# Moving the last batch's q and k work ahead of the expert tiles, in a two-layer attention and expert kernel

**Profiler page.** One profiled execution on the slowest core, in us unless ns is written; L12 is line 12 of the kernel. 1 busy time (PEld: TensorE's weight loads), 2 busy tenths in 40 slices (PEclk: granted clock), 3 DMA queues, 4 the chain that ended last, 5 costly groups with the idle time before them and its releaser, 6 DMA issues. The chain is left out here.

```text
span 399.1 us, 6430 instructions
## 1 busy us (share of the span) xinstructions
PE 328.3 (82%) x2204; PEld 232.8 (58%) x2204; DVE 252.8 (63%) x694; ACT 148.6 (37%) x274; POOL 121.1 (30%) x157
## 2 busy tenths in 40 slices
PE   1855888788989989989989978988898699989920
PEld 0834664478773678874678762467655365656510
DVE  5687656358989778989777981668715343462307
ACT  2621327426357424546424536413043123333300
POOL 3574152015603013704003713002207422333320
PEclk9995799989999999999999998999699989999985
DMA  8980039499874300066300065080316811211026
GB/s 236 379 240 16 0 104 293 108 287 261 324 118 83 88 4 2 2 110 104 87 5 2 0 95 118 2 316 28 92 40 105 156 52 52 77 52 55 27 73 242
DMA packets 35199, 44.23 MB, mean 111 GB/s; under 512 B 4573, under 2 KB 31663, under 8 KB 35040
## 3 DMA queue, kind: packets, MB, share of 16 engines
q1 hardware_dynamic: 31280, 36.16, 34.3%
q0 software_dynamic: 3200, 7.53, 7.1%
q10 hardware_dynamic: 688, 0.13, 0.3%
HBM read 19.19 MB, written 15.64 MB: 87 GB/s over the span
## 5 line engine op out<-in xcount | busy, mean ns | idle before, releaser
L454 POOL TENSOR_TENSOR h_lo<-arena,h_hi 128x512 fp32r<-128x512 f32 x16 | 21.4, 1342 | 110.2 <-ACT h_hi L1061 110.2
L1424 DVE TENSOR_REDUCE nm<-bank 128x2 f32<-128x512 f32 x64 | 40.5, 679 | 11.4 <-PE bank L642 11.3
L226 PE MATMUL bank<-t_hi,w_hi 128*128 128x256 f32 x120 | 39.4, 328 | 7.5 <-DVE t_lo L1354 3.0
L428 POOL DMA_INDIRECT ys_scratch<-q_hat,back x23 | 23.0, 998 | 64.5 <-ACT q_hat L1061 59.6
L1606 DVE TENSOR_TENSOR q_hat<-bank,q_hat 128x256 f32<-128x256 f32 x23 | 9.7, 423 | 45.7 <-ACT q_hat L1199 45.7
L226 PE MATMUL bank<-t_lo,w_hi 128*128 128x256 f32 x120 | 35.0, 291 | 0.0
L226 PE MATMUL bank<-t_hi,w_lo 128*128 128x256 f32 x120 | 34.8, 290 | 0.0
L1633 DVE TENSOR_TENSOR arena<-bank,c_decay 128x512 f32<-128x512 f32 x32 | 21.7, 689 | 18.3 <-PE bank L809 18.3
L226 PE MATMUL bank<-w_hi,h_hi 128*128 128x256 f32 x96 | 30.6, 319 | 1.3 <-DVE h_lo L1354 1.3
L226 PEld LDWEIGHTS bank<-t_hi,w_hi 128*128 128x128 f32 x120 | 24.4, 204 | 10.1 <-ACT ex L1075 3.6
L226 PE MATMUL bank<-w_lo,h_hi 128*128 128x256 f32 x96 | 28.5, 297 | 0.0
(11 more groups left out here) (232 smaller groups left out, 812.4 us busy)
## 6 DMA issues: line engine op xcount, KB each, us to landing
xs_scratch<-q_hat SPq DMA_DIRECT2D x9, 1028.0 KB, 13.6
ex<-in_experts SPq DMA_DIRECT2D x8, 768.0 KB, 10.4
q_hat<-qk_sp SPq DMA_DIRECT2D x42, 128.0 KB, 3.9
arena<-xs_scratch SPq DMA_DIRECT2D x23, 128.5 KB, 2.1
k_hat<-qk_sp SPq DMA_DIRECT2D x18, 128.0 KB
ex<-in_w SPq DMA_DIRECT2D x2, 1024.0 KB, 7.5
arena<-ys_scratch SPq DMA_DIRECT2D x4, 512.0 KB, 5.1
c_decay<-in_c_decay POOLq DMA_DIRECT2D x1, 1024.0 KB, 6.7
```

Of the source, the lines that this page charges most:

```text
L226: ins = pe.matmul(dst, lhs[a], rhs[b], start=first and i == 0, stop=last and i == 2, skip_group_check=True)
L428: pool.indirect_dma_start(ys_dram, bass.IndirectOffsetOnAxis(ap=back[:, k:k + 1], axis=0), y_sb[k % 2], None, bounds_check=2 * NTOK - 1, o ...
L454: pool.tensor_tensor(out=h_lo[:, i % 2, :], in0=hm[i % 2], in1=h_hi[:, i % 2, :].bitcast(F32), op=ALU.subtract).then_inc(S["h_lo"], 1)
L1424: dve.tensor_reduce(nm[:, :, slot(h):slot(h) + 1], bank[3 * (h % 2)][:].rearrange("p (j t) -> p j t", j=NJ), AX.X, ALU.max).then_inc(S["ma ...
```

**Timings so far.**

- time, median of 3: 399.91 us (398.95 to 403.92)
- profiled execution: time, span: 400.91 us, 399.1 us
- mean granted clock: 0.941
- PE busy: 328.3 us (82%)
- DVE busy: 252.8 us (63%)
- ACT busy: 148.6 us (37%)
- POOL busy: 121.1 us (30%)

**Task.**

```python
xn = layernorm(x)
# linear attention, 16 heads of 16, chunks of 128 tokens, decay per head
q, k = rotate(silu(xn @ Wq)), rotate(silu(xn @ Wk)); v = xn @ Wv
scores = einsum('bthd,bshd->bhts', q, k) * D            # D: causal decay
o_intra = einsum('bhts,bshd->bthd', scores, v)
o_inter = einsum('bthd,bhde->bthe', q * decay_q, S)
S_new = lam_C * S + einsum('bshd,bshe->bhde', k * decay_k, v)
g = (o_intra + o_inter) * sigmoid(xn @ Wg1 @ Wg2)
attn = (g * rsqrt(mean(g * g, per head) + eps) * norm_weight) @ Wo
# mixture of experts: 8 experts, the best 2 for each token, softmax weights
h = silu(xn @ wi_0[e]) * (xn @ wi_1[e]) * combine_w[e]
x = x + attn + sum_e(h @ wo[e])
```

**Change tried.** The transposes of the last batch's q and k (`b_turn_qk`), the copies that follow (`b_features`), the first two steps of the split (`b_parts`) and the tanh of the gate are placed ahead of the loop over the tiles. The tanh gets buffers of its own (`tg_late`, in `narrow` and `bo_b`), and ScalarE does a one-column Silu after it. The stacking DMAs of the last batch are issued by SyncE ahead of the tile loads 5, 6 and 7, where GpSimd issued them after the scatters 0, 1 and 2. State, scores, intra and the turn back come two tiles sooner (the inter step two on TensorE and ScalarE too); the squares, the root and the norm take tiles 11, 12 and 13, where all stood at 13. The short matmuls that only keep TensorE busy (`fill`) ahead of the tiles are 6, 7 and 6, where they were 7 and 8.

```diff
@@ SyncE
             for k in range(TILES):
+                if XS <= k < XS + 3:
+                    stacked1(B, k - XS)
                 tile_in(k, first_rows[k] if k < XS else tile_rows(k))
@@ GpSimd
-            def last_stacked(s):
...
                 tile_scatter(k)
-                if k < 3:
-                    last_stacked(k)
@@ TensorE
-                if n == 0 and b == B - 1:
-                    pe.wait_ge(S["last_in"], 2 * QK_IN)
-                elif n == 0:
+                if n == 0:
                     pe.wait_ge(S["q1_in"], (b + 1) * QK_IN)
                     pe.wait_ge(S["k1_in"], (b + 1) * QK_IN)
...
             b_narrow(last)
+            b_gate(last)
+            fill(bank[2], 6)
             b_turn_cat(last - 1, bank[4], cat_late)
-            b_gate(last)
             fill(bank[2], 7)
             b_project(last - 1, bank[4])
+            b_turn_qk(last)
             pe.wait_ge(S["rows"], 1)
-            fill(bank[2], 8)
+            fill(bank[2], 6)
...
-                if 6 <= k < 11:
-                    b_step(last, 2 * (k - 6))
+                if 4 <= k < 9:
+                    b_step(last, 2 * (k - 4))
...
-                if k == 0:
-                    b_turn_qk(last)
-                if k == 2:
+                if k == 1:
                     pe.wait_ge(S["tg"], B)
                     b_state(last)
-                if k == 5:
+                if k == 3:
                     b_inter(last)
-                if 6 <= k < 11:
-                    b_step(last, 2 * (k - 6) + 1)
-                if k == 12:
+                if 4 <= k < 9:
+                    b_step(last, 2 * (k - 4) + 1)
+                if k == 10:
                     b_turn_back(last)
@@ ScalarE
+            def last_gate():
+                act.wait_ge(S["gate_ps"], B)
+                act.wait_ge(S["x_bo"], B)
+                for j in range(NJ):
+                    last = act.activation(tg_late[j], bank[7][:, j * D:(j + 1) * D], ACT.Tanh, scale=0.5)
+                last.then_inc(S["tg"], 1)
+                act.activation(spare[:], nw_c[:, 0:1], ACT.Silu)
...
             b_qkv(last)
+            b_tanh(last)
+            last_gate()
             b_project(last - 1, bank[4])
             tile_turned(0)
             tile_turned(1)
+            b_features(last)
             for k in range(TILES + 2):
...
-                if k == 1:
-                    b_features(last)
-                if k == 2:
-                    b_tanh(last)
-                    b_gate(last)
-                if k == 5:
+                if k == 3:
                     b_inter(last)
+                if k == 6:
+                    b_chunk(last, 0)
                 if k == 8:
-                    b_chunk(last, 0)
-                if k == 10:
                     b_chunk(last, 1)
@@ VectorE
             b_residual(last - 1, bank[4])
+            b_parts(last, 0)
+            b_parts(last, 1)
             for k in range(TILES + 1):
                 if k < TILES:
                     tile_gated(k)
-                if 2 <= k < 5:
-                    b_parts(last, k - 2)
-                if k == 5:
+                if k == 0:
+                    b_parts(last, 2)
+                if k == 2:
                     b_state(last)
-                if 6 <= k < 10:
-                    b_decay(last, 2 * (k - 6), 2 * (k - 6) + 1)
+                if 4 <= k < 8:
+                    b_decay(last, 2 * (k - 4), 2 * (k - 4) + 1)
...
+                if k == 9:
+                    b_sigmoid(last, tg_late)
                 if k == 10:
-                    b_sigmoid(last)
-                if k == 12:
-                    b_gated(last)
-                if k == 13:
+                    b_gated(last, o_sb1, tg_late)
+                if k == 11:
                     b_squares(last)
                     b_mean_squares(last)
+                if k == 12:
                     rsqrt(0, NJ * H, B + 4)
+                if k == 13:
                     b_gated_norm(last)
```

More of the change, by code:

```diff
@@ L123, in build @@
         tick = sb("tick", [P, 1])
+        spare = sb("spare", [P, 1])
         stats = sb("stats", [P, B * NJ, 6])
@@ L193, in build @@
         osb1 = [b1[:, 512:1024], c1[:, 512:1024]]
-        tg = c1[:, 0:512]
+        tg = [c1[:, 0:D], c1[:, D:2 * D]]
+        tg_late = [narrow[:, 0:D], bo_b[:]]
         half = q_hat[:].rearrange("p h t -> p (h t)").bitcast(F32)
@@ L1145, in b_gate @@
                 act.wait_ge(S["kd"], b + 1)
-                act.activation(tg, bank[7][:], ACT.Tanh, scale=0.5).then_inc(S["tg"], 1)
+                act.activation(c1[:, 0:512], bank[7][:], ACT.Tanh, scale=0.5).then_inc(S["tg"], 1)
+            def last_gate():
[5 more added lines that the diff above has]
+                act.activation(spare[:], nw_c[:, 0:1], ACT.Silu)
             def b_tanh(b):
@@ L1634, in b_decay, with b_sigmoid, b_gated @@
                        consts["decay"][:, four * 4:(four + 1) * 4, :], ALU.mult).then_inc(S["sc"], 1)
-            def b_sigmoid(b):
+            def b_sigmoid(b, tg=tg):
                 dve.wait_ge(S["tg"], b + 1)
-                ts(tg, tg, 0.5, 0.5, ALU.mult, ALU.add).then_inc(S["gate"], 1)
-            def b_gated(b, o_sb=o_sb1):
+                for j in range(NJ):
+                    last = ts(tg[j], tg[j], 0.5, 0.5, ALU.mult, ALU.add)
+                last.then_inc(S["gate"], 1)
+            def b_gated(b, o_sb=o_sb1, tg=tg):
                 it = b + 1
@@ L1650, in b_gated @@
                     if j == 0:
-                        tt(o_j, o, tg[:, 0:D].rearrange("p (h e) -> p h e", h=H), ALU.mult).then_inc(S["gated"], 1)
+                        tt(o_j, o, tg[0].rearrange("p (h e) -> p h e", h=H), ALU.mult).then_inc(S["gated"], 1)
                     else:
@@ L1654, in b_gated @@
                 dve.wait_ge(S["o1_sum"], it)
-                tt(o_sb[:, D:2 * D], o_sb[:, D:2 * D], tg[:, D:2 * D], ALU.mult).then_inc(S["gated"], 1)
+                tt(o_sb[:, D:2 * D], o_sb[:, D:2 * D], tg[1], ALU.mult).then_inc(S["gated"], 1)
             def b_squares(b, o_sb=o_sb1):
@@ L1822, in _ @@
                     tile_gated(k)
-                if 2 <= k < 5:
-                    b_parts(last, k - 2)
-                if k == 5:
+                if k == 0:
+                    b_parts(last, 2)
+                if k == 2:
                     b_state(last)
-                if 6 <= k < 10:
-                    b_decay(last, 2 * (k - 6), 2 * (k - 6) + 1)
+                if 4 <= k < 8:
+                    b_decay(last, 2 * (k - 4), 2 * (k - 4) + 1)
                 if k >= 1:
                     tile_turned_back(k - 1)
-                if 6 <= k < 10:
-                    b_decay(last, 2 * (k - 6) + 1, 2 * (k - 6) + 2)
+                if 4 <= k < 8:
+                    b_decay(last, 2 * (k - 4) + 1, 2 * (k - 4) + 2)
+                if k == 9:
+                    b_sigmoid(last, tg_late)
                 if k == 10:
-                    b_sigmoid(last)
-                if k == 12:
-                    b_gated(last)
-                if k == 13:
+                    b_gated(last, o_sb1, tg_late)
+                if k == 11:
                     b_squares(last)
                     b_mean_squares(last)
+                if k == 12:
                     rsqrt(0, NJ * H, B + 4)
+                if k == 13:
                     b_gated_norm(last)
```

**Predicted.** TensorE was taken to bound the expert tiles, with a fixed tail of gather and eight sums. About 8 us removed less 4 us given back is a net gain of about 4 us: 396.0 us, range 392.5 to 399.5.

**Effect.** Change in run time: +0.59%.

The changed kernel takes 402.23 us (median; 399.11 to 406.55) against 400.06 us for the kernel before in the same set of runs: ratio 1.0059, interval 1.0035 to 1.0083. It is slower by 2.2 us where 4 us less were forecast. The execution of 406.55 us fell in a slower state, which the ratios leave out. The profiled execution has a span of 403.0 us; its time, 404.8 us, is 2.6 us above the median.

The account below looks back on a forecast made before the run.

Parts of the forecast that it names:

- A net gain of 4 us from the moved work: Last batch's work moved ahead of or among the expert tiles: about 8 us of waits removed, 4 us given back.
- the new idle time for the rotation sum: Ahead of the tiles: new transposes need the rotation sum, ending at 287.5 us; TensorE idles until then, no size given.
- the wait at the first score: Last batch's first score, at 317.38 us: 2.9 us idle for late stacked q and k, plus 1.7 us slow clock, removed.
- The norm over three tiles: Root steps of the norm, 352 to 356 us: TensorE 1.25 us idle, 0.9 us of it expected back.
- the 1.1 us wait for the tanh: The state step among the expert tiles waits 1.1 us for the tanh; counted as removed.
- the transposes between the tiles: Eight transposes of q and k leave the tile loop; 1.04 us counted as removed.
- 1 to 1.5 us back to DMA: Twelve stacked copies share SyncE's queue with tile loads; a tile load or the first score may wait 1 to 1.5 us.
- The first gated product: ScalarE's four copies and two VectorE steps delay it to near 297.2 us; TensorE waits some 2 us, perhaps 0.5 us clock.
- The danger that was named: Tile loads queued behind the stacks and the held first product drop the clock twice, outweighing the old waits: 402 us.

**Why the forecast was wrong.**

The forecast was 396.0 us from 399.9, 1% less; measured was 0.6% more. The main cause of the measured outcome is the place of a new one-column tile. Allocated between others, it moves by 32 bytes in each partition the tiles that the stacking DMAs of all four batches read and write, and each packet of these copies takes longer. The kernel before with this allocation and nothing else took 403.7 against 398.07 us (ratio 1.0131). The change with the tile allocated last took 394.84 us (ratio 0.9898).

- **The step that failed: the rest of the kernel, its DMA times included, would stay as it was.** The forecast added up waits of the last 110 us alone and put the new tile at nothing. In the two profiles the changed kernel reached that stretch 5.1 us late (267.78 against 262.71 us at the last first-layer residual, the addition of the last batch's feed-forward to x); four traces with this shift reach it between 262.94 and 267.78 us, 265.4 on average, two without it at 261.2 on average, so the figure of one pair is in part chance. With only the five stacking tiles shifted the kernel before took 403.55 us, ratio 1.0136. With the allocation added to the kernel before, the packets of the stacking copies took 108.2 ns on average instead of 89.6, and the hardware queue 146.9 us per DMA engine instead of 136.9, for the same packets and bytes.
- **How a slower DMA becomes time.** With the allocation added to the kernel before, TensorE waited 11.3 us in all for copies into the operands of the scores instead of 6.1 us: 5.2 us more, and the kernel lost 5.2 us by the ratio. Of this 1.6 us are at the first score of the last batch, 2.8 us at copies of small rows in the first layer (one of them took 6.46 us instead of 5.39), 0.8 us at stacking copies of the first layer. The granted clock from 240 to 250 us was 0.66 instead of 0.83: more of that stretch ran at 1.2 GHz instead of 2.4. What the clock adds to the waits is not separated.
- **A net gain of 4 us from the moved work: near, once the tiles lie as before, and in part by luck.** 394.84 against 398.07 us is 3.2 us by the medians, 1.0% by the ratio. The sum left out a wait of 3.0 us for the normed attention rows of the batch before the last, at 281 us, with a clock of 0.59 and 0.56 from 280 to 288 us; the change removed it. The sum also put no price on the new idle time for the rotation sum, 2.2 us with a clock of 0.58 over 4 us behind it. Counted as the forecast counts a slow clock, the first is some 6 us and the second some 4 us (an estimate), so about 2 us of the gain came from outside the sum, while the wait at the first score, its largest term, gave nothing. The norm over three tiles removed its stall (TensorE 4.00 of 4 us busy from 352 to 356 us, 2.75 before), and the 1.1 us wait for the tanh and the transposes between the tiles went.
- **The wait at the first score was mis-sized.** The forecast removed 2.9 us and 1.7 us for a slow clock behind it, and gave 1 to 1.5 us back to DMA. The copies did land sooner, but were needed two tiles sooner, and TensorE waited 3.8 us (3.1 us with the tiles in their old place). From the first issue to the last landing are 16.4 us, at a mean DMA share of 1.02; with GpSimd as issuer they are 15.5 us, so it is the transfers and not their issue that take most of it. With the scores put back to tile 6 and the norm to one tile this wait vanished and the time was the same (ratio 1.0064 against 1.0059): a late tile load took 1.2 us, and the norm's stall returned.
- **The first gated product was over-priced.** VectorE made it late, as forecast, but TensorE waited 1.1 us where 2 us was forecast. TensorE did stand idle for the rotation sum, as the forecast said, 2.2 us, and the clock was 0.58 from 292 to 296 us.
- **The danger that was named, tile loads queued behind the stacks at 402 us: near the measured time, by another cause.** In the changed kernel's trace TensorE waits for no tile load; with the scores and the norm put back one load held it 1.2 us. With the copies issued by GpSimd instead of SyncE the changed kernel took 398.48 us (ratio 1.0002), some 2.3 us less, of which 0.9 us is shown, in the landing. The allocation is worth more: 6.5 us between its two places in the change.

**What to carry to other kernels.**

Read every line of a diff that allocates: a four-byte tile in the middle of the list moves all that come after it, and the addresses of tiles that DMAs read and write belong to what a change changes. Put new small tiles last, and compare the part of the trace ahead of the edit, which should not have moved, before explaining the part that was edited; take several executions of both for it, as single ones reached its end here up to 4.8 us apart with the tiles at the same place. A wait removed at one tile is gained only if the transfer behind it is ready at the new place too: set the issue-to-landing time (16.4 us here) against the tiles between.

**What the runs showed of the hardware.**

- Copies between SBUF tiles (SBUF is the on-chip memory of the tiles) were slower with the tiles 32 or 64 bytes past a multiple of 512 than on it. Hardware-queue time per engine was 136.9 us in place, 143.6 us at 64 bytes past (ratio of the kernel's time 1.0073), 146.9 at 32 bytes past (1.0131) and 148.6 with the stacking tiles alone at 32 bytes past (1.0136), always with 31,280 packets and 36.16 MB. The intervals of 1.0073 and 1.0131 touch; the order of the queue times is the same.
- The extra time lies in the copies' own packets of 1,024 bytes: 89.6 ns on average in place, 101.4 at 64 bytes past, 108.2 at 32 bytes past and 111.6 with the stacking tiles alone at 32 bytes past. Packets of the same size that load weights into tiles that stayed took 47.4 to 48.3 ns in all four traces.
- The Trainium skill, page "DMA: Bandwidth & Descriptors", section "How a descriptor splits into AXI transactions", says that a descriptor which does not start on a multiple of 256 bytes fetches from the boundary below, and that the bytes fetched for nothing still cost beats of 32 bytes. By that rule both shifts cost, and the runs agree. By its count, an estimate from the page, a row of 1,024 bytes takes 33 beats at 32 bytes past and 34 at 64 past instead of 32, 3% and 6% more. Measured are 21% and 13% more for a packet, so neither the size nor the order is that of the beats.
- Whether the read or the write of a copy is the slow side, and whether multiples of 128 or 256 bytes are enough, was not tried. Nor was a shift by a whole 512 bytes, so that the start within 512 bytes counts, and not the place in memory as such, fits these runs but is not shown.
